# Start-up of a gated recurrent layer: weights' product in four PSUM banks, earlier normalization, chain steps dealt out anew

**Profile.** The page is one execution under the profiler, slowest core; times in us unless marked ns, Lnnn a source line. Parts: engine busy times, 40 slices in busy tenths (PEclk is TensorE's granted clock), DMA queues, the critical chain, the costliest instruction groups (busy, mean ns, idle before and its releaser), DMA issues.

```text
span 580.6 us, 10635 instructions; the slowest of 8 cores (569.7 to 580.6 us)
## 1 busy us (share of the span) xinstructions
PE 522.1 (90%) x2824; PEld 236.5 (41%) x2824; DVE 394.4 (68%) x739; ACT 306.8 (53%) x545; POOL 249.1 (43%) x200
## 2 busy tenths in 40 slices
PE   2797897958799999999999999999999999699996
PEld 1343343424244444444444444444444444244442
DVE  4765567346877777777777786868686657656534
ACT  2423444123376766656565656566666665656521
POOL 8100003145444444444455555555554545477232
PEclk9997899879799999999999999999999999989998
DMA  8999905721434344445445444444332323354331
GB/s 178 224 278 171 205 2 184 145 72 41 141 99 146 126 144 131 140 130 147 146 146 146 143 117 144 145 146 147 113 130 87 130 89 115 112 166 155 113 142 73
DMA packets 25570, 78.49 MB, mean 135 GB/s; under 512 B 7076, under 2 KB 7204, under 8 KB 24744
## 3 DMA queue, kind: packets, MB, share of 16 engines
q1 hardware_dynamic: 22488, 63.66, 34.8%
q0 software_dynamic: 3024, 14.16, 12.2%
HBM read 70.33 MB, written 16.91 MB: 150 GB/s over the span
## 4 chain that ended last, share of the span: by engine, by line
PE 59%; ACT 13%; DVE 13%; issue 11%; DMA 2%; DVEq 1%; ACTq 0%; SPq 0%
PE bank L458 17%; PE bank L368 16%; PE bank L475 13%; PE bank L435 4%; DVE pt L894 3%; DMA xb<-x 2%; ACT area L697 2%; ACT L604 2%; PE bank L507 2%; PE bank L480 2%; DVE pz L920 1%; ACT pzb L691 1%; PE bank L360 1%; ACT L697 1%; ACT al_sb L631 1%
## 5 line engine op out<-in xcount | busy, mean ns | idle before, releaser
L295 POOL TENSOR_TENSOR area<-area 128x1024 f32<-128x1024 f32 x31 | 73.0, 2356 | 205.9 <-DVE area L835 205.9
L458 PE MATMUL bank<-wvo_h,xnt_h 128*128 128x512 bf16 x512 | 122.2, 389 | 13.2 <-ACT al_sb L631 8.2
L475 PE MATMUL bank<-wb_h,xnt_h 128*128 128x512 bf16 x512 | 121.5, 380 | 0.0
L458 PEld LDWEIGHTS bank<-wvo_h,xnt_h 128*128 128x128 bf16 x512 | 49.5, 99 | 74.9 <-issue 25.9
L322 POOL TENSOR_TENSOR pzb<-pzb,bkc 128x1024 f32<-128x1024 f32 x32 | 75.3, 2353 | 10.5 <-DMA pzb<-pzs 10.5
L959 DVE TENSOR_TENSOR area<-bank,bbc 128x512 f32<-128x512 f32 x64 | 43.6, 682 | 44.5 <-PE bank L480 44.0
L475 PEld LDWEIGHTS bank<-wb_h,xnt_h 128*128 128x128 bf16 x512 | 48.5, 98 | 55.0 <-issue 0.8
L325 POOL TENSOR_SCALAR_AFFINE_SELECT pzb<-pzb 128x1024 f32<-128x1024 f32 x32 | 63.7, 1990 | 6.5 <-POOL pzb L322 6.5
L368 PE MATMUL bank<-wq_h,xnt_h 128*128 128x512 bf16 x256 | 62.6, 388 | 2.8 <-DMA wq_h<-wq 1.5
L368 PE MATMUL bank<-wal_h,xnt_h 128*128 128x512 bf16 x256 | 63.5, 393 | 0.0
L368 PE MATMUL bank<-wk_h,xnt_h 128*128 128x512 bf16 x256 | 59.7, 379 | 0.0
(11 more groups left out here) (130 smaller groups left out, 735.4 us busy)
## 6 DMA issues: line engine op xcount, KB each, us to landing
pzb<-pzs SPq DMA_DIRECT2D x32, 512.0 KB, 3.9
area<-x SPq DMA_DIRECT2D x32, 512.0 KB, 3.7
out<-area SPq DMA_DIRECT2D x31, 512.0 KB, 6.0
xb<-x SPq DMA_DIRECT2D x23, 512.0 KB, 5.6
wv_h<-wv POOLq DMA_DIRECT2D x2, 1024.0 KB, 31.1
wo_h<-wo POOLq DMA_DIRECT2D x2, 1024.0 KB, 32.2
wb_h<-wb POOLq DMA_DIRECT2D x2, 1024.0 KB, 12.2
pzb<-x POOLq DMA_DIRECT2D x3, 512.0 KB, 15.2
```

Source lines behind the costliest of these rows:

```text
L295: e.tensor_tensor(xr(j), xr(j), tb(j), op=ALU.add).then_inc(s_o, 1)
L458: ins = e.matmul(bank[4 + hf][:], xnt(j, kk), wvo_h[:, co:co + 512], start=(kk == 0), stop=(kk == KCH - 1))
L475: e.matmul(bank[6 + hf][:], xnt(j, kk), wb_h[:, co:co + 512], start=(kk == 0), stop=False)
```

**Old kernel.**

| | before |
|---|---|
| time, median of three runs | 581.12 us |
| profiled execution, time and span of its slowest core | 582.1 us, 580.6 us |
| spans of the eight cores | 569.7 to 580.6 us |
| TensorE matmul busy | 522.1 us (90%) |
| VectorE, ScalarE, GpSimd busy | 394.4, 306.8, 249.1 us |
| TensorE busy in 150 to 350 us | 192.88 of 200 us |
| TensorE busy and granted clock in 48 to 72 us | 20.43 of 24 us, 0.79 |
| the same in 100 to 125 us | 16.51 of 25 us, 0.89 |

**Computes.**

```python
xn = _layernorm(x)                                  # x: 16 x 2048 x 1024
q = (xn @ W_q.T).reshape(B, S, 8, 64);  k = (xn @ W_k.T).reshape(B, S, 8, 64)
v = xn @ W_v.T
b = (q * k).sum(-1) * SCALE
a = -softplus(xn @ W_alpha_w.T + W_alpha_b).reshape(B, S, 8, 64).sum(-1)
# scan over S, in logs with signs, for each head:
#   ln = logaddexp(a + ln, b);  n = exp(a) * n + exp(b) * v;  y = sum over heads of n * exp(-ln)
s = y @ W_o.T
gating = softmax(xn @ router_w.T + router_b)
g = silu(xn @ base_w.T + base_b + 2 * (lora of xn with the gating))
out = x + s * g
```

**Modification.** The two halves of block kb go to banks 0 and 1 or, for odd kb, to banks 6 and 7, and a block waits for the eviction of the block two before it. Inputs 6 to 9 are loaded before the alpha weights, and input 2 goes from the SyncE queue to that of GpSimd. Statistics and normalization of tiles 6 to 8 stand between the q-k multiplications of the head, whose sums (`bq`) follow after all six; transposes of tiles 6 and 7 stand in the key pass. The router logits of the first tiles alternate between banks. Chain steps 2 to 5 stand at steps 3, 5, 7 and 9, and 6 to 9 at blocks 0, 2, 4 and 6. On ScalarE, from chain step 10 on, the attention exponential comes ahead of the decays, and the exponentials that the carried state needs move to the odd chain step. The preparation of the low-rank weights (`lb_parts`) moves from block 7 to block 1.

```diff
         def rm_bank(i):
-            return bank[0] if i < HEAD else bank[4] if i < L else bank[3]
+            if i < HEAD:
+                return bank[(0, 6, 0, 6, 0, 7)[i]]
+            return bank[4] if i < L else bank[3]
+
+        def vo_bank(kb, hf):
+            return bank[6 * (kb % 2) + hf]
...
         def schedule(n):
-            chain = {6: 2, 7: 3, 8: 4}
+            chain = {3: 2, 5: 3, 7: 4, 9: 5}
             for i in range(L):
                 yield i, None, chain.get(i)
-            chain = {2: 5, 3: 6, 5: 7, 6: 8, 7: 9}
+            chain = {0: 6, 2: 7, 4: 8, 6: 9}
...
         def ln_tile(i):
-            t = {1: 7, 3: 8, 5: 9, 7: 10, 8: 11}.get(i) if i < L else i + 2
+            t = {1: 9, 7: 10, 8: 11}.get(i) if i < L else i + 2
...
         def xT_tile(i):
-            t = {1: 6, 3: 7, 5: 8, 7: 9, 9: 10}.get(i) if i < L else i + 1
+            t = {0: 8, 2: 9, 9: 10}.get(i) if i < L else i + 1
...
-            for i in range(3, HEAD):
+            for i in range(2, HEAD):
                 load_x(i)
             load_w("wk", dwk, wk_h, 0)
             load_w("wk", dwk, wk_h, 1)
...
+            for i in range(HEAD, L):
+                load_x(i)
             load_w("wal", dwal, wal_h, 0)
             load_w("wal", dwal, wal_h, 1)
...
             def q(i):
                 e.wait_ge(s_xnt, i + 1)
-                if 2 <= i <= L:
+                if i == HEAD:
+                    e.wait_ge(s_lg, HEAD - 2)
+                if i == L:
+                    e.wait_ge(s_voa, KCH)
+                elif 2 <= i < L:
                     e.wait_ge(s_qsb, i - 1 if i < HEAD else i)
...
             def vo(kb):
 
                 for hf in range(2):
-                    if kb > 0:
-                        e.wait_ge((s_voa, s_vod)[hf], kb)
+
+                    if kb >= 2:
+                        e.wait_ge((s_voa, s_vod)[hf], kb - 1)
+                    elif kb == 1:
+                        e.wait_ge((s_qsb, s_prod)[hf], L)
...
             for i in range(HEAD):
                 k(i)
+                if i in (2, 4):
+                    xT(HEAD + i // 2 - 1)
...
                 if c is not None:
+                    if c >= L and 0 <= c - 6 < NS:
+                        w_exp(c - 6)
                     if c % 2 == 0 and 0 <= c // 2 - 1 < NP:
                         decays(c // 2 - 1)
                     if c % 2 == 1 and 0 <= (c - 3) // 2 < NP:
+                        carry_weights((c - 3) // 2)
                         gate_exp((c - 3) // 2)
-                    if 0 <= c - 6 < NS:
+                    if c < L and 0 <= c - 6 < NS:
                         w_exp(c - 6)
...
             for i in range(HEAD):
                 qk(i)
+                if i % 2 == 0:
+                    ln_stats(HEAD + i // 2)
+                else:
+                    norm(HEAD + i // 2)
+            for i in range(HEAD):
                 bq(i)
-            ln_stats(HEAD)
-            norm(HEAD)
...
-                if kb == KCH - 1:
+                if kb == 1:
                     lb_parts()
```

More of the change, by code:

```diff
@@ L280, in pool_prog @@
             e.memset(ncsf[:], 0.0).then_inc(s_const, 1)
-            for i in range(HEAD, NXH):
+            for i in range(L, NXH):
                 load_x(i)
@@ L380, in k @@
             def k(i):
-                if 2 <= i <= L:
+                if i == HEAD:
+                    e.wait_ge(s_lg, HEAD)
+                if i == L:
+                    e.wait_ge(s_vod, KCH)
+                elif 2 <= i < L:
                     e.wait_ge(s_prod, i - 1 if i < HEAD else i)
@@ L389, in alpha @@
                 if i == 0:
+                    e.wait_ge(s_const, 6)
                     e.wait_ge(s_wab, 8)
@@ L414, in rm @@
                     e.wait_ge(s_eal, HEAD)
-                if i > 0 and (i < L or i == NS - 1):
+                if 2 <= i < HEAD:
+                    e.wait_ge(s_lg, i - 1)
+                elif HEAD <= i < L or i == NS - 1:
                     e.wait_ge(s_lg, i)
@@ L434, in vo @@
                             wait_w(e, "wo", m // 4)
-                        ins = e.matmul(bank[hf][:],
+                        ins = e.matmul(vo_bank(kb, hf)[:],
                                        wv_h[:, m * 1024 + kb * 128:m * 1024 + (kb + 1) * 128],
@@ L636, in vo_out @@
                 e.wait_ge(s_vo, 2 * kb + 1)
-                e.activation(out=wvo_h[:, kb * 1024:kb * 1024 + 512], in_=bank[0][:],
+                e.activation(out=wvo_h[:, kb * 1024:kb * 1024 + 512], in_=vo_bank(kb, 0)[:],
                              func=AF.Copy).then_inc(s_voa, 1)
@@ L653, in decays @@
             def decays(p):
-                po = p % RP
                 e.wait_ge(s_ab, p + 1)
@@ L666, in decays @@
                              bias=pt[:, 127:128]).then_inc(s_ee, 1)
[L667 to L671, removed]
                 e.wait_ge(s_zt, p + 1)
@@ L676, in decays, with carry_weights @@
                 e.activation(out=lnz[:], in_=zt[:, zo:zo + 128], func=AF.Ln).then_inc(s_lnz, 1)
+            def carry_weights(p):
+                po = p % RP
+                if p >= RP:
+                    e.wait_ge(s_ncf, p - RP + 1)
+                e.wait_ge(s_pt, p + 1)
+                for r in (0, 64):
+                    e.activation(out=epr[r:r + 40, po:po + 1], in_=pt[:, 127:128],
+                                 func=AF.Exp).then_inc(s_ep, 1)
                 e.wait_ge(s_pz, p + 1)
@@ L714, in act_prog @@
             e.activation(out=rm_h[:], in_=srm, func=AF.Copy).then_inc(s_rmh, 1)
-            ln_rstd(HEAD)
+            ln_rstd(6)
+            xnt_out(6)
+            ln_rstd(7)
+            xnt_out(7)
+            ln_rstd(8)
             for i, kb, c in schedule(NS + L):
@@ L802, in vo_out @@
                 e.wait_ge(s_vo, 2 * kb + 2)
-                e.tensor_copy(wvo_h[:, kb * 1024 + 512:(kb + 1) * 1024], bank[1][:]).then_inc(s_vod, 1)
+                e.tensor_copy(wvo_h[:, kb * 1024 + 512:(kb + 1) * 1024], vo_bank(kb, 1)[:]).then_inc(s_vod, 1)
             def lb_parts():
@@ L1044, in load_xr @@
                 e.dma_start(xr(j), dx[s, r, :]).then_inc(s_xr[j % 3], 16)
-            for i in range(3):
+            for i in range(2):
                 e.dma_start(xbuf(i), dx[rows(i)[0], rows(i)[1], :]).then_inc(s_xhead[i], 16)
```

**Outcome.** Run time went down by 4.7%.

The change takes the kernel from 581.57 us to 554.18 us (medians of four runs on the same chip), a ratio of 0.953 with a 95% interval of 0.9502 to 0.9558. The prediction, 554 us, stands almost on it. Two of its three terms do not. All times here are medians of a kernel's fast runs: in some runs the cores of one die are slower at a lower granted clock (about 623 us instead of 581 for the kernel before), and these are left out.

The account below looks back on a forecast made before the run. The prediction took TensorE to set the time, busy about 96% of every stage from 150 us on. Gains of 6 (head), 16 (weights' product) and 5 (steady part) make 27 of 581 us: 554 us, between 545 and 566.

Parts of the forecast that it names:

- the head: Before the weights' product: inputs 6 to 8 no longer stop TensorE, the key pass pays; net gain 6 us.
- The term for the steady part: Steady part: TensorE waits 8.2 us for the softplus exponential, held behind the decay chain; the reordering takes back 5.
- The key pass: Key pass in the head: about 5 us per two products against 3.5, so some 3 to 4 us lost.
- the gain between the alpha projections: Alpha projections in the head: inputs 6 to 8 no longer stop TensorE between them; no separate size given.
- The term for the weights' product: First block to first attention value matmul: four banks and fewer chain steps cut 56 us to about 40, gain 16.
- The strongest way to the other side: Longer key pass and late sums starve alpha projections, clock falls, earlier chains stall tiles 6 to 9: 584 us; slower 0.04.

**Why the prediction was right, and which of its terms were not.**

The time was right, 554.18 us measured and 554 predicted, but by terms that erred in opposite directions, so that the closeness is luck. The prediction had the head giving 6 us, the weights' product 16 and the steady part 5. By the medians of the eight cores' traces the head cost 4.4, the product gave 12.4 and everything after it gave 16.1; between the slowest cores of the two kernels it was a cost of 7.8 and gains of 17.8 and 17.9.

**The main cause is the order of ScalarE's work.** With nothing changed but that order the kernel took 560.2 us against 580.5 for the kernel before, run beside it, which is 20.3 us of the whole change's 27.4. Before, ScalarE did a pair's decays, then waited for VectorE's last step of that chain (`pz`) to make the carried state's weights (`cwr`), then did the attention exponential (`pzb`), and only then went on to what TensorE needs: the eviction of the weights' product (`wvo_h`) or the silu and softplus. Its timeline before, in the weights' product:

```profile
119.73 0.31 ACT L676 ACTIVATE lnz<-zt 40x128 f32<-40x128 f32 x1
122.46 0.64 ACT L681 ACTIVATE cwr<-pz 40x128 bf16<-40x128 f32 x2 [2.43 <-DVE pz L920]
123.13 1.06 ACT L691 ACTIVATE pzb<-pzb 128x1024 f32<-128x1024 f32 x1
124.09 0.58 ACT L637 ACTIVATE wvo_h<-bank 128x512 bf16<-128x512 f32 x1
```

TensorE first used the sums of `pzb` at 162.2 us and `cwr` at 191.7, yet the two stood 4 us ahead of the eviction, whose matmuls had ended at 118.3 us, and TensorE was idle for 6.57 us. With only the carried state's exponentials moved to the next chain step the kernel took 562.6 us against 582.0, and the longest wait for an eviction was 3.01 us. The Trainium skill, PSUM — Partial Sum Buffer, "Engine vs sequencer instructions", says that ScalarE's queue is strict FIFO; these lines agree, with 2.43 us in which the later eviction could not pass the waiting `cwr`.

**The term for the steady part was mis-sized.** The prediction counted the 8.2 us that TensorE waited for the softplus exponential (`al_sb`) and took 5 of it. Its lines before, in one pair of the steady part:

```profile
285.29 0.64 ACT L681 ACTIVATE cwr<-pz 40x128 bf16<-40x128 f32 x2 [0.97 <-DVE pz L920]
285.95 1.06 ACT L691 ACTIVATE pzb<-pzb 128x1024 f32<-128x1024 f32 x1
...
292.68 0.59 ACT L631 ACTIVATE al_sb<-bank 128x512 f32<-128x512 f32 x1
```

```profile
293.41 1.89 PE L458 MATMUL bank<-wvo_h,xnt_h 128*128 128x512 bf16 x8 [1.30 <-ACT al_sb L631]
```

With the reordering alone the wait fell to 0.6 us, so that the place was right. The reason given was one of two: the prediction blamed the attention exponential behind the decay chain, but with that left in place and only the carried state's exponentials moved the wait was gone too, and with only the attention exponential moved 0.2 us was left. Either move is enough, and either cuts the time per pair from 30.5 to 29.4 us. The sum left out two things. The wait for the carried state, 4.7 us before, went to 2.6. And behind a long wait TensorE ran at the lower of its two levels, 1.2 GHz (granted clock 0.50 from 507.5 to 510.8 us). The eight matmuls behind the wait for the carried state, before and after, in the slowest cores:

```profile
507.50 3.57 PE L458 MATMUL bank<-wvo_h,xnt_h 128*128 128x512 bf16 x8 [4.73 <-DVE ncsf L864]
```

```profile
481.86 1.89 PE L479 MATMUL bank<-wvo_h,xnt_h 128*128 128x512 bf16 x8 [2.57 <-DVE ncsf L897]
```

The same happened at the entry to the steady part, where the first sixteen value matmuls took 6.11 us behind a wait of 4.16 us for the gates, and 3.62 us after the change. This gain came with the weights' product and not with ScalarE's order: with the order alone a wait of 3.6 us was left there, and with the product's changes alone none on any core. Adding up for the two slowest cores: 8.2 for the softplus waits, 2.2 for the shorter carried-state wait, about 2.3 for the slow matmuls behind it (1.68, and 0.57 in the next eight, 2.46 against 1.89), 2.5 at the entry and 0.8 for another wait that vanished make 16.0 of the 17.9 us by which these cores differ after the product. The other 1.9 us are not traced to a wait, and the 2.3 for the slow matmuls holds for these two cores: on five of the eight cores the eight matmuls still took more than 1.89 us after the change.

**The step that failed in sign was the head.** "Inputs 6 to 8 no longer stop TensorE between the alpha projections ... Net I expect 6 us" became a loss of 4.4. The key pass grew by 5.5 us where 3 to 4 had been priced (the prediction's own figures, 5 us against 3.5 for each two products, give 4.5 over the three). The waits there were priced rightly: TensorE waits 3.3 us for the three normalizations in every core. What the price left out are the transposes of tiles 6 to 8, about 1.4 us, which moved in from between the alpha projections. Input 2, moved behind the query weights, added 1.8 us that the prediction had not seen; with that load put back the key pass began at 33.1 us instead of 34.8. The failing term is the gain between the alpha projections: a net of 6 needed about 10 us there, and 2.9 were measured. The stops did not go away but changed place: TensorE's waits in that stage were 6.2 to 6.9 us on the eight cores before and 3.9 to 7.3 after. Tile 9 still stopped it for 3.31 us, with an alpha product at the lower clock behind it (3.02 us instead of 1.90), and in the slowest core waits of 1.26 and 1.60 us for copies and products of the queries came in, the first of them behind a chain step that had moved there. With the old head under the other two parts the kernel took 551.8 us; the difference from 554.2 is within the measurement's intervals, and the stages of the two traces show where it lies.

**The term for the weights' product was right in size and wrong about its cause.** "About 40 us" was measured as 39.0 in the slowest core and 39.9 in the median of the cores. The gain of 16 was read from the slowest core, which spent 57 us there; between the slowest cores it was 17.8, and 12.4 between the medians, as the median core had spent 52. But of the 12.4 us, 5.6 came with the reordering alone, two banks still in place. The changes of the product alone gave 9.4 us in the stretch and cost 5.7 in the alpha stage before it, into which chain steps had moved: the kernel took 572.4 us instead of 580.5. Only with the reordering, which takes the ScalarE waits out of the chain steps, do they cost little there; on top of it the product's part is worth 8.4 us (560.2 to 551.8). How much of the 8.4 us is the banks, the dealing or the earlier `lb_parts` stays open.

**The strongest way to the other side did not come**, though parts of it did: the longer key pass, the lower clock behind new gaps in the head and the stalls by earlier chain steps all appear in the traces. They cost a few microseconds, and not the 30 that 584 us would have needed.

**What to carry to other kernels.**

On an engine that works in program order, look for a wait on another engine's chain that stands ahead of work the bottleneck needs soon, and move the waiting instruction to a place where its input is long ready; here that one move was worth 19.5 us, more than two extra banks with new dealing (8.2 us alone). Price a wait of the matmul engine with the time at the lower clock that can follow it, and not by its own length alone. Before calling a stage of one core the kernel's, compare all cores. And when a sum comes out right, check its terms stage by stage: this one was right with a head that lost what it should have gained.

**What the runs showed of the hardware.**

A small VectorE operation took almost eight times its length beside a GpSimd one. The subtraction `pz` takes 0.28 us (median of 16), but in the kernel before it took 2.17 us in the weights' product and ended as a GpSimd addition ended:

```profile
119.89 2.34 POOL L322 TENSOR_TENSOR pzb<-pzb,bkc 128x1024 f32<-128x1024 f32 x1 [1.12 <-DMA pzb<-pzs]
```

```profile
120.21 2.17 DVE L920 TENSOR_TENSOR pz<-pt,lnz 40x128 f32<-40x128 f32 x1 [0.98 <-ACT lnz L676]
```

The one ends at 122.23 us, the other at 122.38. This is why ScalarE's wait for `pz` was as long as 2.43 us. The Trainium skill, SBUF — State Buffer, "SBUF: two separate sides", describes the port pair that the two engines share as an exclusive lock that is held for the whole instruction, and names VectorE operations with two inputs in SBUF beside GpSimd ones that read SBUF; the trace agrees, with 1.9 us added to an operation of 0.28 that has two such inputs. No run here separated the two engines. The cores of the kernel before differ in it: the two with two such long subtractions in the weights' product, of 1.97 to 2.18 us, spent 56.8 and 56.2 us there, the two with none 50.7, and the four with one 51.0 to 53.9.

The length of a wait alone did not say what the clock would do behind it. Behind the wait of 4.7 us for the carried state the next eight matmuls took 3.18 to 3.57 us on all eight cores of the kernel before. Behind the wait of 2.57 us at the same place after the change they took 1.89 us on three cores and 2.39 to 3.57 us on the other five.
